# Writing a loop of expert tiles out in full, loading its owners sixteen at a time without a check, and taking weight pieces out of a layer norm

## The chip, the core and the metric

The kernel runs on one core of a Trainium2 chip. The metric is the time of one execution in microseconds (us), measured on the device. Three runs of the kernel before gave 878.8, 879.01 and 881.46 us; their median is 879.01 us.

## The reference, cut to what matters

Two layers are computed on 4096 tokens of 128 numbers: each is an attention and then a feed-forward of eight experts, every part added to its input. The change touches the first layer's feed-forward alone:

```python
xf = layernorm(x).reshape(-1, 128)                   # 4096 tokens
scores = softmax(xf @ gate_w.T + gate_b)             # 8 experts
top_w, top_idx = top_k(scores, 2)                    # shares, normed to 1
h = silu((xf @ gw.T + gb) * (xf @ uw.T + ub))        # per expert, hidden 408
y += share * (h @ dw.T + db)                         # its two experts per token
```

## The kernel before

The kernel is written engine by engine: in each stage every engine has its own list of instructions, run in order, and the engines meet at semaphores. A stage ends in a barrier of all engines. The stages are front (the first attention), route0, experts0, attend1, route1, experts1. PE is the matmul engine, DVE the vector engine, ACT the scalar engine, POOL the engine that issues the gathers of rows by index, SP the one that issues most other transfers.

**route0** normalises the 4096 tokens in eight groups of 512 (class Scores: DVE, POOL, PE and ACT work on a group in turn, and POOL's last operation on it, sc.low, lets SP write the group's rows to memory). PE turns the normed group (L839) and multiplies it by the gate (L847), DVE copies the scores out (L826). Then DVE alone makes the softmax and the top two (up to L1128, "chosen"); PE counts the chosen with two matmuls ("counted"), DVE works out each token's slot (L1137 to L1172), and PE inverts that list with 64 matmuls in two halves (L1055), for which ACT (L1096, L1099) and DVE (L1163 to L1169) make the operands. The result gives the rows to gather, and for each tile of 256 slots its owner, the expert whose weights it needs. There are 39 tiles (SLOT_TILES).

Meanwhile the weights of the eight experts are prepared: 24 pieces (up, gate and down of each), every one turned by PE (`turn`, L1018), copied to bf16 by ACT (`high`, L1065), subtracted from itself by PE (`cut`, L1027) and the rest copied by ACT again (`low`, L1070). SP loads an expert's three pieces into one of three staging buffers (`load`, L978 and L980); expert e can be loaded when the pieces of expert e-3 have been turned. Six pieces (EARLY) are put between the groups of the layer norm by `between`; up to COUNTED = 12 pieces come before PE waits for "chosen", up to NAMED = 20 before the inversion, and the last four behind it. While the norm runs the early pieces have two banks of their own; after it they use four, two of which the norm has left.

**experts0** runs 39 tiles through a pipeline over three steps: PE turns the gathered rows (L1296), one step later does gate and up (24 matmuls, L1309), one step later down (24 matmuls, L1321); ACT and DVE make the hidden layer in between, SP writes the result, POOL gathers up to eight tiles ahead and on every fourth tile also splits the second layer's weights into two bf16 parts (L1272 to L1276). The weights' address depends on the tile's owner, so PE, ACT and DVE each load owners from SBUF into registers, with a check of every value that it lies between 0 and 7. Seven steps stand written out, then a loop of two passes of sixteen steps, then two steps more. Each part loads its owners first: 7 values, 19 in each pass (sixteen and three from before), 3 at the end. `steps` builds this for every engine, SP's without owners.

The second layer's route1 uses the same class Scores with nothing between its groups.

Of the kernel before, what the change touches and what calls it, by code (L numbers as in the profile page):

```python
# [20 lines left out]
ds = bass.ds  # L21
# [37 lines left out]
def at_least(eng, sem, value):  # L59

    if not (isinstance(value, int) and value <= 0):
        eng.wait_ge(sem, value)


def rounds(eng, count, body):

    body(0)
    with eng.Fori(1, count) as it:
        body(it)


def groups(eng, step, peeled, tail):


    for s in range(peeled):
        step(s, s % 2)
    with eng.Fori(peeled // 2, GROUPS // 2) as it:
        for v in range(2):
            step(it * 2 + v, v)
    for s in range(GROUPS, GROUPS + tail):  # L80
        step(s, s % 2)
# [699 lines left out]
class Scores:  # L781
# [47 lines left out]
                    dve.tensor_copy(out, sc).then_inc(self.s_ready, 1)  # L829
        groups(dve, step, 4, 3)  # L830

    def tensor(self, pe, between=None):
        def step(s, v):

            if is_group(s):
                pe.wait_ge(self.ln.xn_ready, s + 1)
                at_least(pe, self.xt_copied, s - 1)
                for t in range(G):
                    last = pe.transpose(self.xt_ps[v][:, t * P:(t + 1) * P], self.ln.xn[v][:, t, :],  # L839
                                        self.T.identF[:, :])  # L840
                last.then_inc(self.xt_done, 1)
            if is_group(s - 1):
                g, w = s - 1, 1 - v
                pe.wait_ge(self.xt_copied, g + 1)
                at_least(pe, self.s_ready, g - 1)
                for t in range(G):
                    last = pe.matmul(self.s_ps[w][:, t * E:(t + 1) * E], self.xnT[w][:, t * P:(t + 1) * P],  # L847
                                     self.T.gateT[:, self.gate, :], start=True, stop=True)
                last.then_inc(self.s_done, 1)
        if between is None:  # L850
            groups(pe, step, 4, 1)
        else:
            for s in range(GROUPS + 1):
                step(s, s % 2)
                between(s)

    def scalar(self, act, between=None):
        def one(g, v):
            act.wait_ge(self.xt_done, g + 1)
            at_least(act, self.s_done, g - 1)  # L860
            act.copy(self.xnT[v][:, :], self.xt_ps[v][:, :]).then_inc(self.xt_copied, 1)
            act.copy(self.T.XHL[:, ds(g * G, G), 0, :], self.ln.xn[v][:, :, :]).then_inc(self.high, 1)

        def body(it):
            for v in range(2):
                one(2 * it + v, v)
        if between is None:
            rounds(act, GROUPS // 2, body)
        else:
            for g in range(GROUPS):  # L870
                one(g, g % 2)
                between(g)


class Chain:
# [28 lines left out]


STAGED = 3
EARLY, COUNTED, NAMED = 6, 12, 20


def gather_rows(pool, T, q):  # L910
# [8 lines left out]
def route0(nc, I, T):  # L919


    with ExitStack() as ctx:
# [31 lines left out]

        def weights(n, half):

            e, bank = n // 3, ring[2 + n % 2 if n < EARLY else n % 4]
            if n % 3 == 2:
                return T.WD[:, half, e, :], bank[0:R0, :]
            return (T.WU, T.WG)[n % 3][:, half, e, :], bank[:, 0:F0]  # L960
# [6 lines left out]
        with nc.Block() as block:  # L967
            @block.sync
            def _(sp):

                rows = T.rows_dram.rearrange("(n p) d -> p n d", p=P)

                def load(e):
                    v = e % STAGED
                    at_least(sp, w_turned, 3 * (e - STAGED + 1))
                    chunks = slice(e * C0, (e + 1) * C0)
                    for name, out in (("L0_ffn_up_w", up[v]), ("L0_ffn_gp_w", gp[v])):
                        sp.dma_start(out[:, :, :], I[name].rearrange("e (c r) d -> r (e c) d", r=R0)[:, chunks, :])\  # L978
                            .then_inc(w_in[v], 16)
                    sp.dma_start(down[v][:, :], I["L0_ffn_down_w"][e, :, :]).then_inc(w_in[v], 16)  # L980
                for e in range(STAGED):
                    load(e)
                for g in range(GROUPS):
                    sp.wait_ge(sc.low, g + 1)
                    sp.dma_start(rows[:, g * G:(g + 1) * G, :],
                                 T.XHL[:, g * G:(g + 1) * G, :, :].rearrange("p t a d -> p t (a d)")).then_inc(rows_out, 16)
                    if g == 6:
                        load(3)
                for e in range(4, E):
                    load(e)  # L990

            @block.gpsimd
# [9 lines left out]
            def _(pe):  # L1002
                def turn(n):
                    e = n // 3
                    v = e % STAGED
                    pe.wait_ge(w_in[v], 48 * (e // STAGED + 1))
                    if n < EARLY + 2:
                        at_least(pe, w_low, n - 1)
                    elif n < EARLY + 4:
                        pe.wait_ge(sc.xt_copied, GROUPS)  # L1010
                    else:
                        pe.wait_ge(w_low, n - 3)
                    for c in range(C0):
                        if n % 3 == 2:
                            out, src, eye = weights(n, 0)[1][:, c * P:(c + 1) * P], down[v][:, c * R0:(c + 1) * R0], P
                        else:
                            out, src, eye = weights(n, 0)[1][:, c * R0:(c + 1) * R0], (up, gp)[n % 3][v][:, c, :], R0
                        last = pe.matmul(out, src, T.identF[0:eye, 0:eye], start=(c == 0), stop=False, skip_group_check=True)  # L1018
                    last.then_inc(w_turned, 1)

                def cut(n):
                    pe.wait_ge(w_high, n + 1)
                    if n == 0:
                        pe.wait_ge(minus_set, 1)
                    high, bank = weights(n, 0)
                    rows = R0 if n % 3 == 2 else P
                    pe.matmul(bank, minus[0:rows, 0:rows], high, start=False, stop=True, skip_group_check=True).then_inc(w_cut, 1)  # L1027
# [5 lines left out]
                        if n > first:  # L1033
                            cut(n - 1)

                def between(s):
                    n = s - 3
                    if n >= 0:
                        turn(n)
                    if n >= 1:  # L1040
                        cut(n - 1)
                sc.tensor(pe, between)
                cut(EARLY - 1)
                split(EARLY, COUNTED)
                pe.wait_ge(chosen_ready, 1)
                m = chosen[:, :, :].rearrange("p e t -> p (e t)")
                pe.matmul(pre_ps[:, 0:E * TILES], T.before[:, :], m, start=True, stop=True)
# [13 lines left out]
            def _(act):  # L1061
# [14 lines left out]
                        if n > first:  # L1076
                            low(n - 1)

                def between(g):
                    n = g - 3  # L1080
                    if n >= 0:
                        high(n)
                    if n >= 1:
                        low(n - 1)
                sc.scalar(act, between)
                act.wait_ge(shifted_ready, 1)
                act.activation(PR[:, :, :], sc.SC[:, :, :], ACT.Exp).then_inc(exp_ready, 1)
                high(EARLY - 1)
                low(EARLY - 2)
                low(EARLY - 1)  # L1090
                split(EARLY, COUNTED)
                split(COUNTED, NAMED)

                def rows_named(k):
# [89 lines left out]
def experts0(nc, I, T):  # L1184


    with ExitStack() as ctx:
        a = Alloc(nc, ctx, "experts0")
        LAG = 5
        RING = AHEAD  # L1190
        BODY = 2 * RING
        SUB = ST // P
        HC = C0 // 2
        HW = HC * ST
# [22 lines left out]
        def live(p):  # L1217
            return not isinstance(p, int) or 0 <= p < SLOT_TILES

        def owners_from(eng, first, back, count):  # L1220

            _, values = nc.values_load_multi_w_load_instructions(
                T.owner[0:1, ds(first, count + back)], engines=[eng.engine], min_val=0, max_val=E - 1)
            return lambda n: values[n + back]

        HEAD, BACK = RING - 1, 3

        def steps(step, experts=True, tail=2):


            def run(eng):
                def some(first, back, count, start):
                    owner = owners_from(eng, first, back, count) if experts else None
                    for n in range(count):
                        step(start + n, (n if back == 0 else HEAD + n) % RING, lambda ago, n=n: owner(n - ago))
                some(0, 0, HEAD, 0)
                with eng.Fori(0, (SLOT_TILES - HEAD) // BODY) as it:
                    some(it * BODY + (HEAD - BACK), BACK, BODY, it * BODY + HEAD)
                if experts:
                    owner = owners_from(eng, SLOT_TILES - BACK, BACK, 0)  # L1240
                for n in range(tail):
                    step(SLOT_TILES + n, (SLOT_TILES + n) % RING, lambda ago, n=n: owner(n - ago))
            return run

        def one(ap):
# [769 lines left out]
```

## Time and profile before

| | |
|---|---|
| median of three runs | 879.01 us |
| the profiled execution's own time | 878.45 us |
| its span, first to last instruction | 876.5 us |
| route0, from DVE's first instruction to the stage's end | 241.3 to about 322 us |
| experts0 | about 322 to 531 us |
| PE, DVE, ACT, POOL busy over the span | 76%, 71%, 61%, 41% |

The profile is one execution. Times in it are counted from the span's start; 1.95 us of the execution lie outside the span. Busy time leaves out what an engine's sequencer does by itself (register loads, checks, jumps); an idle time whose end the profile cannot lay to another engine is marked "issue".

### The profile page before, as it was taken

The page shows a single profiled execution, that of the slowest core. Times are in us where ns is not written, and L with a number is a line of the kernel's source. Part 1 is how long each engine was busy: PE and PEld are TensorE (multiplying, and loading weights), DVE is VectorE, ACT ScalarE, POOL GpSimd, SP SyncE. Part 2 cuts the span into 40 slices and gives each one's busy share as a digit, 9 for nine tenths or more (in the row PEclk, how much of TensorE's full clock was granted, in tenths as well). Part 3 has the DMA queues.
Part 4 walks back from the last instruction along what each step waited for, and adds up shares of the span by engine and source line. Part 5 has one row for each costly group of instructions (what it writes and reads, how often), then busy time and mean ns, then how long its engine had stood idle before and what let it go on. Part 6 is the DMA issues. An engine that isn't in the chain of part 4 may idle for free. (4 is left out here: it accounts for less than half of the span.)

```text
span 876.5 us, 24912 instructions
## 1 busy us (share of the span) xinstructions
PE 664.1 (76%) x8097; PEld 567.0 (65%) x8098; DVE 622.9 (71%) x1732; ACT 532.0 (61%) x1065; POOL 363.2 (41%) x427
## 2 busy tenths in 40 slices
PE   5679999999679558699959991277657243999977
PEld 3459999999568448698958990255447121677665
DVE  7957777777585926588838881467758389699987
ACT  4647767767436727588838880154433089888863
POOL 6345555555361048887727104777507000000000
PEclk8879999999758878899979996678995555899999
DMA  7897799983054212342313212222100120000002
GB/s 200 106 118 111 111 112 109 112 109 33 0 142 121 65 46 78 83 111 75 89 37 73 45 32 64 57 72 66 43 1 0 27 76 0 1 0 0 0 26 72
DMA packets 78416, 57.53 MB, mean 66 GB/s; under 512 B 13824, under 2 KB 73632, under 8 KB 78208
## 3 DMA queue, kind: packets, MB, share of 16 engines
q1 hardware_dynamic: 71360, 42.65, 28.3%
q0 software_dynamic: 5824, 13.51, 6.3%
q8 instruction: 47, 0.77, 0.4%
q10 hardware_dynamic: 1152, 0.33, 0.2%
q14 instruction: 33, 0.27, 0.1%
HBM read 26.10 MB, written 9.39 MB: 40 GB/s over the span
## 5 line engine op out<-in xcount | busy, mean ns | idle before, releaser
L914 POOL DMA_INDIRECT part_xs<-rows_dram,part_source x78 | 81.3, 1043 | 84.2 <-DVEq L1181 41.6
L402 POOL TENSOR_TENSOR front_split<-front_probs,front_split 128x512 bf16<-128x512 f32 x64 | 72.9, 1159 | 81.4 <-ACT front_probs L661 81.4
L1337 ACT ACTIVATE experts_gated<-experts_g_ps,build_gb 102x256 f32<-102x256 f32 x156 | 64.9, 467 | 50.8 <-PE experts_g_ps L1309 49.1
L1429 POOL DMA_INDIRECT attend_rows<-ys_dram,build_slot x64 | 64.0, 999 | 68.3 <-POOLq L117 49.8
L1370 DVE SCALAR_TENSOR_TENSOR experts_z<-experts_u_ps,build_ub,experts_gated 102x256 f32<-102x256 f32 x156 | 67.6, 478 | 19.8 <-issue 9.2
L1321 PE MATMUL experts_y_ps<-part_WD,experts_hh 102*128 x936 | 63.0, 221 | 8.6 <-issue 6.7
L1309 PE MATMUL experts_g_ps<-experts_xt,part_WG 128*102 128x256 bf16 x468 | 67.8, 284 | 1.5 <-issue 1.3
L1309 PE MATMUL experts_u_ps<-experts_xt,part_WU 128*102 128x256 bf16 x468 | 66.1, 279 | 0.0
L1321 PEld LDWEIGHTS experts_y_ps<-part_WD,experts_hh 102*128 102x128 bf16 x936 | 56.7, 98 | 13.4 <-issue 10.8
L1362 DVE TENSOR_TENSOR experts_hh<-experts_hidden,experts_hh 102x512 bf16<-102x512 f32 x78 | 57.9, 782 | 3.0 <-ACT experts_hidden L1346 2.9
L658 ACT ACTIVATE front_split<-front_st 128x512 bf16<-128x512 f32 x64 | 38.4, 600 | 28.9 <-PE front_st L522 28.9
L1309 PEld LDWEIGHTS experts_g_ps<-experts_xt,part_WG 128*102 x468 | 53.8, 133 | 2.1 <-issue 1.9
L1309 PEld LDWEIGHTS experts_u_ps<-experts_xt,part_WU 128*102 x468 | 54.5, 130 | 0.1
L1343 ACT ACTIVATE experts_hh<-experts_z 102x512 bf16<-102x512 f32 x78 | 48.9, 627 | 8.6 <-DVE experts_z L1370 7.0
L1892 DVE TENSOR_TENSOR experts_hh<-experts_hidden,experts_hh 128x512 bf16<-128x512 f32 x64 | 44.3, 693 | 10.9 <-ACT experts_hh L1839 10.2
L1785 PE MATMUL experts_banks<-experts_XG,build_W 128*128 (+1 forms) x192 | 46.0, 392 | 5.8 <-DVE experts_XG L1871 5.8
L1828 ACT CAST experts_XG<-experts_banks 128x512 f32 (+1 forms) x16 | 38.3, 2510 | 19.9 <-PE experts_banks L1771 19.8
L651 ACT COPY front_scores<-front_st 128x512 f32<-128x512 f32 x64 | 37.7, 588 | 20.2 <-PE front_st L492 20.1
L1799 PEld LDWEIGHTS experts_banks<-build_W,experts_hh 128*128 128x128 bf16 x768 | 44.5, 98 | 6.7 <-issue 4.3
L1799 PE MATMUL experts_banks<-build_W,experts_hh 128*128 (+1 forms) x768 | 46.6, 219 | 2.3 <-DVE experts_Y L1887 2.3
L1346 ACT ACTIVATE experts_hidden<-experts_z 102x512 f32<-102x512 f32 x78 | 48.1, 617 | 0.0
L492 PE MATMUL front_st<-front_Q,front_Wrel 96*128 96x32 bf16 x1024 | 46.4, 193 | 0.0
(321 smaller groups left out, 1777.1 us busy)
## 6 DMA issues: line engine op xcount, KB each, us to landing
front_K<-front_k_planes SPq DMA_DIRECT2D x96, 128.0 KB, 4.9
front_Q<-front_q_planes SPq DMA_DIRECT2D x96, 64.0 KB, 4.8
ys_dram<-experts_ys SPq DMA_DIRECT2D x39, 128.0 KB
experts_w<-in_L_ffn_w_dram POOLq DMA_DIRECT2D x16, 256.0 KB, 3.6
front_scores<-in_ctx_dram SPq DMA_DIRECT2D x8, 256.0 KB, 4.9
build_X<-in_x_dram SPq DMA_DIRECT2D x8, 256.0 KB, 5.2
rows_dram<-build_XHL SPq DMA_DIRECT2D x8, 256.0 KB, 3.2
attend_cg<-build_ctxT SPq DMA_DIRECT2D x8, 256.0 KB, 2.4
```

The lines of the kernel that those rows point to most:

```text
L402: pool.tensor_tensor(by_half(split[w][:, 1, :], part), by_bank(probs[:, part, :]), by_half(split[w][:, 0, :], part), ALU.subtract).then_in ...
L492: last = pe.matmul(by_pair(u, part)[:, :, :, i:i + 2], Wrel[:, (part * SEQ // 2 + i) // 2, :, :].rearrange("r h j -> r (h j)"), q4[:, :, : ...
L914: pool.indirect_dma_start(T.xs[q % AHEAD][:, s, :], None, T.rows_dram[:, :], bass.IndirectOffsetOnAxis(ap=T.source[:, b:b + 1].bitcast(U32 ...
L1309: last = pe.matmul(ps[j][0:R0, c * ST:(c + 1) * ST], one(W[:, wh, ds(e, 1), cc * R0:(cc + 1) * R0]), xt[v][:, xh, :], start=(n == 0), stop ...
L1321: last = pe.matmul(y_ps[u][:, sub, :], hh[u][:, xh, c, sub * P:(sub + 1) * P], one(T.WD[:, wh, ds(e, 1), c * P:(c + 1) * P]), start=(c == ...
L1337: last = act.activation(gated[j][:, c * ST:(c + 1) * ST], g_ps[j][0:R0, c * ST:(c + 1) * ST], ACT.Identity, bias=one(T.gb[:, ds(e, 1), j * ...
L1343: act.activation(hh[v][:, 0, j * HC:(j + 1) * HC, :].rearrange("p c t -> p (c t)"), z[j][:, :], ACT.Silu).then_inc(high, 1)
L1346: act.activation(hidden[j][:, :], z[j][:, :], ACT.Silu).then_inc(silu_ready, 1)
L1362: dve.tensor_tensor(h[:, 1, :], hidden[j][:, :], h[:, 0, :], ALU.subtract).then_inc(low, 1)
L1370: last = dve.scalar_tensor_tensor(z[j][:, c * ST:(c + 1) * ST], u_ps[j][0:R0, c * ST:(c + 1) * ST], one(T.ub[:, ds(e, 1), j * HC + c:j * H ...
L1429: pool.indirect_dma_start(rows[g % 2][:, t, k, :], None, T.ys_dram[:, :], bass.IndirectOffsetOnAxis(ap=T.slot[:, k, g * G + t:g * G + t + ...
L1799: last = pe.matmul(bank[4 + w][:, m * P:(m + 1) * P], hh[w][:, xh, c, m * P:(m + 1) * P], flat2(T.W2[:, wh, ds(ee, 1), c * P:(c + 1) * P]) ...
```

## The change

In experts0, `steps` no longer makes a loop: all 39 steps and the two or five behind them are written out for PE, ACT, DVE and SP. Owners are loaded at steps 0, 16 and 32, up to sixteen values at once (16, 16 and 7), and their check is dropped. In route0, nothing stands between the groups of the layer norm any more: PE and ACT run it in the loop that route1 uses, and all 24 pieces come behind it. COUNTED goes from 12 to 8, so that 8 pieces stand before the wait for "chosen" and 12, where there were 8, between it and the inversion. All pieces use the four banks, and the fourth expert's load moves from behind the seventh group's row write to behind the eighth's.

```diff
@@ Scores.tensor, Scores.scalar
-        if between is None:
-            groups(pe, step, 4, 1)
-        else:
-            for s in range(GROUPS + 1):
-                step(s, s % 2)
-                between(s)
+        groups(pe, step, 4, 1)
...
-EARLY, COUNTED, NAMED = 6, 12, 20
+COUNTED, NAMED = 8, 20
@@ route0
-            e, bank = n // 3, ring[2 + n % 2 if n < EARLY else n % 4]
+            e, bank = n // 3, ring[n % 4]
...
-                    if g == 6:
-                        load(3)
-                for e in range(4, E):
+                for e in range(STAGED, E):
                     load(e)
...
-                    if n < EARLY + 2:
-                        at_least(pe, w_low, n - 1)
-                    elif n < EARLY + 4:
+                    if n < 2:
                         pe.wait_ge(sc.xt_copied, GROUPS)
-                    else:
-                        pe.wait_ge(w_low, n - 3)
+                    at_least(pe, w_low, n - 3)
...
-                sc.tensor(pe, between)
-                cut(EARLY - 1)
-                split(EARLY, COUNTED)
+                sc.tensor(pe)
+                split(0, COUNTED)
                 pe.wait_ge(chosen_ready, 1)
...
-                sc.scalar(act, between)
+                sc.scalar(act)
                 act.wait_ge(shifted_ready, 1)
                 act.activation(PR[:, :, :], sc.SC[:, :, :], ACT.Exp).then_inc(exp_ready, 1)
-                high(EARLY - 1)
-                low(EARLY - 2)
-                low(EARLY - 1)
-                split(EARLY, COUNTED)
+                split(0, COUNTED)
                 split(COUNTED, NAMED)
@@ experts0
-        def owners_from(eng, first, back, count):
+        OWNERS = 16
+
+        def owners_from(eng, first):
             _, values = nc.values_load_multi_w_load_instructions(
-                T.owner[0:1, ds(first, count + back)], engines=[eng.engine], min_val=0, max_val=E - 1)
-            return lambda n: values[n + back]
+                T.owner[0:1, first:min(first + OWNERS, SLOT_TILES)], engines=[eng.engine], min_val=0, max_val=E - 1,
+                skip_runtime_bounds_check_because="an owner counts the experts that begin at or below a tile, less one")
+            return values
...
-                some(0, 0, HEAD, 0)
-                with eng.Fori(0, (SLOT_TILES - HEAD) // BODY) as it:
-                    some(it * BODY + (HEAD - BACK), BACK, BODY, it * BODY + HEAD)
-                if experts:
-                    owner = owners_from(eng, SLOT_TILES - BACK, BACK, 0)
-                for n in range(tail):
-                    step(SLOT_TILES + n, (SLOT_TILES + n) % RING, lambda ago, n=n: owner(n - ago))
+                owner = {}
+                for n in range(SLOT_TILES + tail):
+                    if experts and n % OWNERS == 0 and n < SLOT_TILES:
+                        for i, value in enumerate(owners_from(eng, n)):
+                            owner[n + i] = value
+                    step(n, n % RING, lambda ago, n=n: owner[n - ago])
+                    if experts:
+                        owner.pop(n - 2, None)
```

## Rows read from the trace of the kernel before

**Rows 1.** Busy time of each engine in the stretch of experts0; PEclk the granted clock.

```profile
322.00:531.00 209.00, 176.75 (x2028) 170.75 (x2028) 150.94 (x312) 149.38 (x313) 121.01 (x122) 0.93 0.28 69
```

**Rows 2.** PE in time order where the loop is entered: start, us, in brackets idle.

```profile
363.82 0.60 PE L1296 MATMUL experts_xt_ps<-build_identB,part_xs 128*128 128x128 bf16 x4 [6.91 <-issue]
...
369.80 0.39 PE L1296 MATMUL experts_xt_ps<-build_identB,part_xs 128*128 128x128 bf16 x4
...
374.02 0.39 PE L1296 MATMUL experts_xt_ps<-build_identB,part_xs 128*128 128x128 bf16 x4
```

**Rows 3.** PE in time order where the loop jumps back for its second pass.

```profile
448.96 0.61 PE L1296 MATMUL experts_xt_ps<-build_identB,part_xs 128*128 128x128 bf16 x4 [11.21 <-issue]
...
455.04 0.39 PE L1296 MATMUL experts_xt_ps<-build_identB,part_xs 128*128 128x128 bf16 x4
```

**Rows 4.** PE in time order behind the loop, first matmuls of the written-out end.

```profile
522.24 0.85 PE L1309 MATMUL experts_g_ps<-experts_xt,part_WG 128*102 128x256 bf16 x6 [1.31 <-issue]
```

**Rows 5.** All engines in time order at the start of experts0.

```profile
322.42 0.59 POOL L1264 DMA_DIRECT2D experts_w<-in_L_ffn_w_dram  x1 [2.53 <-POOLq L967]
...
325.35 1.03 PE L1296 MATMUL experts_xt_ps<-build_identB,part_xs 128*128 128x128 bf16 x8 [7.15 <-issue]
```

**Rows 6.** Busy time in two stretches behind the loop's entry; PEclk third from the end.

```profile
364.00:367.00 3.00, 3.00 (x18) 2.94 (x17) 1.63 (x3) 0.84 (x2) 2.39 (x3) 0.50 0.18 48
369.00:374.00 5.00, 5.00 (x70) 4.97 (x68) 4.38 (x10) 4.64 (x11) 4.08 (x5) 1.00 0.30 79
```

**Rows 7.** PE in time order, the step in which POOL splits weights (391.71 to 397.17).

```profile
391.71 0.39 PE L1296 MATMUL experts_xt_ps<-build_identB,part_xs 128*128 128x128 bf16 x4
...
397.17 0.39 PE L1296 MATMUL experts_xt_ps<-build_identB,part_xs 128*128 128x128 bf16 x4
```

**Rows 8.** Who POOL waited for in the first pass (365 to 437): total, times, longest.

```profile
POOL part_xs L914 <- PE experts_xt_ps L1296: 5.2, 6, 1.7
```

**Rows 9.** All engines in time order, route0's layer norm: first and last of DVE.

```profile
241.96 0.87 DVE L141 BATCH_NORM_STATS2 route_ln_stats<-build_X 128x6 f32<-128x128 f32 x4
...
273.50 0.19 DVE L826 TENSOR_TENSOR route_SC<-route_s_ps,build_gb 128x32 f32<-128x32 f32 x1 [1.74 <-PE route_s_ps L847]
```

**Rows 10.** All engines in time order, route1's layer norm: first and last of DVE.

```profile
655.36 0.87 DVE L141 BATCH_NORM_STATS2 route_ln_stats<-build_X 128x6 f32<-128x128 f32 x4
...
682.61 0.19 DVE L829 COPY route_SC<-route_s_ps 128x32 f32<-128x32 f32 x1 [1.51 <-PE route_s_ps L847]
```

**Rows 11.** Route0 in time order: turns of pieces 0, 6 and 11, "chosen", and the counts' copy.

```profile
255.99 2.01 PE L1018 MATMUL route_ring<-build_identF,route_up 102*128 102x102 f32 x8
...
276.07 1.11 PE L1018 MATMUL route_ring<-build_identF,route_up 102*128 102x102 f32 x8
...
281.26 1.03 PE L1018 MATMUL route_ring<-build_identF,route_down 128*102 128x128 f32 x8
...
281.42 1.28 DVE L1128 TENSOR_TENSOR route_chosen<-route_one 128x256 bf16<-128x256 f32 x1
...
283.88 0.42 DVE L1137 COPY route_tot<-route_tot_ps 128x256 f32<-128x256 f32 x1
```

**Rows 12.** Route0 in time order: loads of experts 5 and 6, and the first use of 5.

```profile
279.15 0.27 SPq L978 DMA_DIRECT2D route_up<-in_L_ffn_up_w_dram  x1
...
283.25 0.32 SPq L978 DMA_DIRECT2D route_up<-in_L_ffn_up_w_dram  x1
...
287.64 1.14 PE L1018 MATMUL route_ring<-build_identF,route_up 102*128 102x102 f32 x8 [1.00 <-DMA route_down<-in_L_ffn_down_w_dram]
```

**Rows 13.** Route0 in time order: the inversion's operands and its two halves.

```profile
295.38 2.38 ACT L1096 ACTIVATE route_named<-build_W,build_iotaP 128x2496 bf16<-128x2496 bf16 x1
...
302.89 3.85 PE L1055 MATMUL route_tot_ps<-route_named,build_W 128*128 128x156 bf16 x32 [7.94 <-ACT route_named L1099]
...
306.38 2.75 DVE L1169 TENSOR_TENSOR route_named<-build_W,route_blocks 128x2496 bf16<-128x2496 bf16 x1
...
309.23 3.97 PE L1055 MATMUL route_tot_ps<-route_named,build_W 128*128 128x156 bf16 x32 [2.49 <-issue]
```

More of the change, by code:

```diff
@@ L830, in vector, with tensor @@
         groups(dve, step, 4, 3)
-    def tensor(self, pe, between=None):
+    def tensor(self, pe):
         def step(s, v):
@@ L849, in step, with scalar @@
                 last.then_inc(self.s_done, 1)
-        if between is None:
-            groups(pe, step, 4, 1)
-        else:
-            for s in range(GROUPS + 1):
-                step(s, s % 2)
-                between(s)
[L857 to L862, printed above, removed]
+        groups(pe, step, 4, 1)
+    def scalar(self, act):
         def body(it):
             for v in range(2):
-                one(2 * it + v, v)
-        if between is None:
-            rounds(act, GROUPS // 2, body)
-        else:
-            for g in range(GROUPS):
-                one(g, g % 2)
-                between(g)
+                g = 2 * it + v
+                act.wait_ge(self.xt_done, g + 1)
+                at_least(act, self.s_done, g - 1)
+                act.copy(self.xnT[v][:, :], self.xt_ps[v][:, :]).then_inc(self.xt_copied, 1)
+                act.copy(self.T.XHL[:, ds(g * G, G), 0, :], self.ln.xn[v][:, :, :]).then_inc(self.high, 1)
+        rounds(act, GROUPS // 2, body)
 class Chain:
@@ L1006, in turn @@
                     pe.wait_ge(w_in[v], 48 * (e // STAGED + 1))
-                    if n < EARLY + 2:
-                        at_least(pe, w_low, n - 1)
-                    elif n < EARLY + 4:
+                    if n < 2:
                         pe.wait_ge(sc.xt_copied, GROUPS)
-                    else:
-                        pe.wait_ge(w_low, n - 3)
+                    at_least(pe, w_low, n - 3)
                     for c in range(C0):
@@ L1034, in split @@
                             cut(n - 1)
[L1036 to L1041, printed above, removed]
-                sc.tensor(pe, between)
-                cut(EARLY - 1)
-                split(EARLY, COUNTED)
+                sc.tensor(pe)
+                split(0, COUNTED)
                 pe.wait_ge(chosen_ready, 1)
@@ L1077, in split @@
                             low(n - 1)
[L1079 to L1084, printed above, removed]
-                sc.scalar(act, between)
+                sc.scalar(act)
                 act.wait_ge(shifted_ready, 1)
                 act.activation(PR[:, :, :], sc.SC[:, :, :], ACT.Exp).then_inc(exp_ready, 1)
-                high(EARLY - 1)
-                low(EARLY - 2)
-                low(EARLY - 1)
-                split(EARLY, COUNTED)
+                split(0, COUNTED)
                 split(COUNTED, NAMED)
@@ L1190, in experts0 @@
         RING = AHEAD
-        BODY = 2 * RING
         SUB = ST // P
@@ L1218, in live @@
             return not isinstance(p, int) or 0 <= p < SLOT_TILES
-        def owners_from(eng, first, back, count):
+        OWNERS = 16
+        def owners_from(eng, first):
             _, values = nc.values_load_multi_w_load_instructions(
-                T.owner[0:1, ds(first, count + back)], engines=[eng.engine], min_val=0, max_val=E - 1)
-            return lambda n: values[n + back]
-        HEAD, BACK = RING - 1, 3
+                T.owner[0:1, first:min(first + OWNERS, SLOT_TILES)], engines=[eng.engine], min_val=0, max_val=E - 1,
+                skip_runtime_bounds_check_because="an owner counts the experts that begin at or below a tile, less one")
+            return values
         def steps(step, experts=True, tail=2):
             def run(eng):
[L1232 to L1235, printed above, removed]
-                some(0, 0, HEAD, 0)
-                with eng.Fori(0, (SLOT_TILES - HEAD) // BODY) as it:
-                    some(it * BODY + (HEAD - BACK), BACK, BODY, it * BODY + HEAD)
-                if experts:
-                    owner = owners_from(eng, SLOT_TILES - BACK, BACK, 0)
-                for n in range(tail):
-                    step(SLOT_TILES + n, (SLOT_TILES + n) % RING, lambda ago, n=n: owner(n - ago))
+                owner = {}
[6 more added lines that the diff above has]
+                        owner.pop(n - 2, None)
             return run
```

## The prediction, made before the change was run

> **What bounds the kernel now.** I read the busy times by stage first, then PE in order of time through experts0, then the waits, and last all engines through route0. In experts0 PE is busy for 176.75 of 209 us at a mean granted clock of 0.93 [rows 1], more than DVE (150.94) or ACT (149.38), so the stage goes at PE's pace, and what PE idles there is lost. In order of time the steps follow each other without idle, one every 4.22 us (369.80 to 374.02) [rows 2], but for three places at which PE waits for nothing that another engine does. They are exactly where owners are loaded: 6.91 us at the loop's entry [rows 2], 11.21 us where it jumps back [rows 3], 1.31 us behind it [rows 4]. A fourth lies at the stage's start: POOL begins at 322.42, PE only at 325.35, 2.93 us later, though the first rows were gathered long before [rows 5].
>
> The chain of waits as the page prints it reaches back only to the second layer, so for route0 I follow the order of time: layer norm on all engines, then DVE alone from the scores to "chosen" and on to the inversion's operands, then PE's inversion.
>
> **The price of an owner.** 3 values cost 1.31 us of PE's idle time, 19 cost 6.91, so a checked value costs (6.91 - 1.31) / 16 = 0.35 us and a load 0.26 us besides [rows 2, 4]. The start fits: 7 x 0.35 = 2.45 of the 2.93 us [rows 5]. The second pass loads 19 values too and idles 4.30 us longer, 11.21 against 6.91: that is the jump back [rows 2, 3].
>
> How the 0.35 divides between load and check no row shows. Bounds: an unchecked value costs nothing (all of it is the check) or 0.35 (the check is free). PE passes 138 weight loads and matmuls in 5.00 us, 0.036 us each [rows 6]; a comparison with two bounds is a few instructions, so I put it at three or four of these, 0.13, and take 0.22 for the bare load. The Trainium skill (Runtime: NRT & Kernel Launch, Instruction fetch mechanics) says that a sequencer's load costs about 0.2 us for each register, many at once included; no row here shows it, and by 0.20 the sum below would be 1 us lower. It speaks against the reading that sixteen at once cost as one.
>
> **Experts0, what goes.** The three idle times: 6.91 + 11.21 + 1.31 = 19.43 us. Behind the two long ones PE starts at half its granted clock (0.50 in 364 to 367, 1.00 in 369 to 374) [rows 6], and the next step takes 5.98 us behind the entry and 6.08 behind the jump, against 4.22: 1.76 + 1.86 = 3.62 [rows 2, 3]. Together 23.05 us.
>
> **What comes.** At step 0 sixteen values in place of seven: 16 x 0.22 - 7 x 0.35 = 1.07. At step 16: 0.26 + 16 x 0.22 = 3.78, and again a cold step, 1.8: 5.58. At step 32 seven values: 0.26 + 1.54 = 1.80, and half a cold step, 0.9, as an idle time so short may or may not cost the clock: 2.70. POOL's split of weights slows DVE and ACT in every fourth step, 5.46 us against 4.22 [rows 7]; one of the eight splits now falls into the entry's idle time, and needs 1.24 of its own. Together 10.59 us, net -12.46. At the bounds: with free loads 1.24 + 0.26 + 0.26 - 2.45 = -0.7, net -23.7; with 0.35 per value 3.15 + 7.66 + 4.5 + 1.24 = 16.6, net -6.5.
>
> Three other edits I cost at nothing. Waits that take their value from the loop's register become constants; PE hides it, as its matmuls already follow without idle. The loads on DVE and ACT run beside PE's, as now: DVE's copy waits for PE's first turn at both long stalls; were PE's load quicker than theirs, the rest of theirs would show. And POOL waits for PE 5.2 us in 72 [rows 8], so it has room for the 4 us that PE stays away less in each 18.
>
> **Route0.** From the first statistics to the last scores the norm takes 31.73 us (241.96 to 273.69) [rows 9]. Route1 runs the same class with nothing between, and in the loops that route0 now gets: 27.44 (655.36 to 682.80) [rows 10]. So the norm ends 4.29 us sooner, at 269.4, and "chosen", 9.01 us later (282.70 less 273.69) [rows 9, 11], at 278.4.
>
> But the pieces that filled the norm are owed later. PE comes out of the norm at half clock (in route1 it never leaves it), so the first two turns cost 2.0 us each, as the first does now, and then 1.04 each (276.07 to 281.26 for five) [rows 11]: piece 7 is turned from 269.2 + 4.0 + 5 x 1.04 = 278.4. From the last turn to the counts' copy it is now 2.62 us (281.26 to 283.88) [rows 11], so the copy comes at 281.0 in place of 283.88. DVE, ready at 279.6, waits 1.4 us for it; 2.9 of the 4.29 are left.
>
> Then the weights. The fourth expert's load needs piece 2 turned, about 274.3, behind SP's last row write; loads follow each other at 4.10 us and land 8.49 us after their issue [rows 12]. The sixth expert's load waits for piece 8, which stands behind the counts, 282.1; the seventh's follows at 286.3 and lands at 294.8. Pieces 18 and 19 and ACT's copies take 3.6 more: ACT is free for the inversion's operands at 298.4, where it is at 295.38 now, 3.0 later. From there to the first half it is 7.51 us (295.38 to 302.89) [rows 13]: PE starts at 305.9, and ends this half at 309.8. DVE's operand for the second half is ready at 306.2 (309.13 less 2.9), so that half now follows without a pause, on a warm clock about 2.0 to 2.3 in place of 3.97 (an estimate, half of it): 312.1, where it now ends at 313.20. Route0 gives 1.1 us; bounds are +3 (ACT's delay in full, the second half cold and pieces slower) and -4.3 (all of the norm's gain). The last four pieces, the gathers, the barrier and all stages after experts0 move along unchanged.
>
> **The sum.** -12.46 - 1.1 = -13.6: 878.45 - 13.6 = 864.9 for the profiled execution, which lies 0.56 below the median of 879.01. I predict 865 us.
>
> **Rivals.**
> - The load is the price, the check nearly free (or not really dropped): 0.35 per value. Net -6.5, with route0 between -1.1 and +2: 871 to 875. For it: nothing shows the check by itself. Against: it would have to cost less than any instruction of PE [rows 6].
> - Sixteen values cost about as much as one: loads at their 0.26. Net -22.5 to -23.7, with route0 -1.1 to -4.3: 851 to 856. For it: the 0.26 besides the values is small. Against: only a check of 0.3 us leaves room for it.
> - Slower: written-out code arrives too slowly. PE's list for the stage grows from 25 written steps to 41, all run once, and each must be fetched. The point from which it decides is the gain of 13.6 us over the 32 steps that were in the loop, 0.43 us a step; at 0.5 a step the time is 881. Against: the first pass of the loop is code run for the first time too, and its steps take 4.22 us [rows 2] like the second's 4.2. The Trainium skill (the same section) says that engines prefetch only in sequence and that a taken branch outside of the fetched part stalls; by that rule, with which the 4.30 us at the jump agree, written-out code is the better case.
> - The pieces come later than I have it: PE's clock stays at half through all eight (2.56 us each with its cut in place of 1.04): the counts come 9 us later, and the kernel ends at 870 to 875. Against: behind the loop's entry dense matmuls bring the full clock back within about 4 us [rows 2, 6].
>
> **Chances.** Forecast 0.50, load as the price 0.22, loads nearly free 0.18, slow fetch 0.06, pieces late 0.04. The forecast's own range is 860 to 870. The range of 854 to 873 us leaves out the lower part of the third case, the upper part of the second and the fetch: under 2 in 10. A change under 0.3% (2.6 us) can't be told from none. Faster: the forecast, the second and third case and most of the last, 0.93; of the slow fetch and the rest 0.04 slower and 0.03 same.
>
> **What would show it.** PE's idle at the 17th tile's turn should be near 3.8 us and at the 33rd near 1.8, with no 11 us left anywhere in experts0; PE's first turn some 4 us behind POOL's first transfer; the steps between at 4.2. In route0 the last score copy 27.4 us behind the first statistics, the counts' copy late by 1 to 2 us on DVE, ACT's operand behind the weights at about 298, and the inversion's end near 312. I am wrong if the idle times at steps 16 and 32 give another price per value than 0.22, if steps get longer than 4.3, or if the inversion ends behind 314.

## The result, and the profile after

The changed kernel takes 852.65 us, the median of four runs (851.98 to 853.2); the kernel before took 879.25 us beside it. The ratio is 0.9692, with a 95% interval of 0.9674 to 0.971. Forecast were 865 us and a range of 854 to 873: the sign was right, the size only half, and the time lies just below the range.

The profiled execution took 851.98 us, its span is 850.0. Against 878.45 and 876.5 that is 26.47 us less. To place them I take four marks from both traces: DVE's first statistics of route0, POOL's first transfer of experts0, the end of DVE's last copy there, and the first statistics of route1.

| stretch | before | after | difference |
|---|---|---|---|
| up to the first statistics (its code is unchanged) | 241.96 | 240.33 | -1.63 |
| from there to POOL's first transfer (route0) | 80.46 | 78.86 | -1.60 |
| from there to the last copy of experts0 | 208.49 | 183.44 | -25.05 |
| from there to the end | 345.59 | 347.37 | +1.78 |

The first and the last line are scatter: in the profiles of the kernels below, with the same code in these stretches, the first statistics come between 239.93 and 241.91 us, and the last stretch takes 344.97 to 349.11. So experts0 gave 25.05 of the 26.47.

PE's turns of tiles in experts0, in time order (start, duration, engine, line, idle time in brackets), answer to [rows 2, 3]. L1260 is what was L1296. Ahead of them POOL's first transfer, which answers to [rows 5]:

```profile
319.19 0.58 POOL L1228 DMA_DIRECT2D experts_w<-in_L_ffn_w_dram  x1 [2.46 <-POOLq L955]
320.12 1.01 PE L1260 MATMUL experts_xt_ps<-build_identB,part_xs 128*128 128x128 bf16 x8 [5.06 <-issue]
...
351.20 0.39 PE L1260 MATMUL experts_xt_ps<-build_identB,part_xs 128*128 128x128 bf16 x4
355.39 0.39 PE L1260 MATMUL experts_xt_ps<-build_identB,part_xs 128*128 128x128 bf16 x4
...
392.28 0.38 PE L1260 MATMUL experts_xt_ps<-build_identB,part_xs 128*128 128x128 bf16 x4 [0.46 <-issue]
396.65 0.39 PE L1260 MATMUL experts_xt_ps<-build_identB,part_xs 128*128 128x128 bf16 x4
...
423.76 0.39 PE L1260 MATMUL experts_xt_ps<-build_identB,part_xs 128*128 128x128 bf16 x4
...
464.21 0.38 PE L1260 MATMUL experts_xt_ps<-build_identB,part_xs 128*128 128x128 bf16 x4 [0.33 <-issue]
468.66 0.39 PE L1260 MATMUL experts_xt_ps<-build_identB,part_xs 128*128 128x128 bf16 x4
```

Where the loop was entered and where it jumped back nothing is to be seen any more (351.20 to 355.39 is a plain step of 4.19, and the turn at 423.76, where the jump was, has no idle time ahead of it). A load of sixteen owners leaves 0.46 us of idle time, one of seven 0.33. The turn behind each comes 4.37 and 4.45 us later, at a granted clock of 1.00 in both steps, so no cold step, that is, none at half clock, follows. PE's first turn stands 0.93 us behind POOL's first transfer, where it stood 2.93.

The busy times say the same. The stretch is laid around experts0 as that of [rows 1] is. The columns are those of [rows 1]: PE, weight loads, DVE, ACT, POOL, the granted clock, the DMA share, GB/s.

```profile
318.77:502.72 183.95, 173.66 (x2028) 167.16 (x2028) 151.42 (x312) 149.48 (x313) 121.39 (x122) 0.97 0.31 79
```

PE does the same work (2028 matmuls), in 173.66 against 176.75 us (less, as fewer steps run at half clock: 0.97 against 0.93), in a stretch 25.05 us shorter; DVE's 151.42 and ACT's 149.48 are those of before.

Route0 in time order answers to [rows 9, 11, 13]:

```profile
240.33 0.87 DVE L141 BATCH_NORM_STATS2 route_ln_stats<-build_X 128x6 f32<-128x128 f32 x4
...
266.96 2.01 PE L1001 MATMUL route_xt_ps<-build_identF,route_up 102*128 102x102 f32 x8
267.15 0.19 DVE L826 TENSOR_TENSOR route_SC<-route_s_ps,build_gb 128x32 f32<-128x32 f32 x1 [1.51 <-PE route_s_ps L847]
268.77 1.91 PE L1001 MATMUL route_xt_ps<-build_identF,route_gp 102*128 102x102 f32 x8
...
270.81 1.91 PE L1001 MATMUL route_ring<-build_identF,route_down 128*102 128x128 f32 x8
272.86 1.12 PE L1001 MATMUL route_ring<-build_identF,route_up 102*128 102x102 f32 x8
...
279.43 0.42 DVE L1104 COPY route_tot<-route_tot_ps 128x256 f32<-128x256 f32 x1 [1.82 <-PE route_tot_ps L1024]
...
296.55 2.38 ACT L1063 ACTIVATE route_named<-build_W,build_iotaP 128x2496 bf16<-128x2496 bf16 x1
...
304.06 6.00 PE L1031 MATMUL route_tot_ps<-route_named,build_W 128*128 128x156 bf16 x64 [7.94 <-ACT route_named L1066]
310.09 0.24 DVE L1145 COPY route_source_f<-route_tot_ps 128x78 f32<-128x78 f32 x1 [4.08 <-PE route_tot_ps L1031]
```

The norm ends 27.01 us behind its first statistics (267.34 less 240.33), where it took 31.73. Then the pieces are owed: three turns at half clock (2.01, 1.91, 1.91), the fourth at 1.12; DVE waits 1.82 us for the counts; ACT comes to the inversion's operands 56.22 us behind the first statistics, 2.80 later than before. The inversion runs through in 6.00 us, and is over at 69.7 us where it was at 71.2.

### The profile page after: what moved, and what is told of

Its sections match the earlier page's. It is cut to its first block and busy times, and to the rows that moved or that the text cites. A ratio compares the mean times of both kernels' runs of the same rounds, so it can differ in the third digit from the quotient of the medians.

```text
span 850.0 us, 24247 instructions
## 1 busy us (share of the span) xinstructions
PE 661.9 (78%) x8082; PEld 568.2 (67%) x8097; DVE 623.4 (73%) x1731; ACT 531.0 (62%) x1064; POOL 363.2 (43%) x427
## 5 line engine op out<-in xcount | busy, mean ns | idle before, releaser
L1273 PE MATMUL experts_g_ps<-experts_xt,part_WG 128*102 128x256 bf16 x468 | 65.4, 277 | 0.2 <-DVE experts_xt L1320 0.2
L1273 PEld LDWEIGHTS experts_g_ps<-experts_xt,part_WG 128*102 x468 | 51.5, 128 | 0.7 <-issue 0.6
L1749 PE MATMUL experts_banks<-experts_XG,build_W 128*128 (+1 forms) x177 | 41.8, 387 | 6.9 <-DVE experts_XG L1835 6.2
```

The lines of the kernel that those rows point to most:

```text
L1273: last = pe.matmul(ps[j][0:R0, c * ST:(c + 1) * ST], one(W[:, wh, ds(e, 1), cc * R0:(cc + 1) * R0]), xt[v][:, xh, :], start=(n == 0), stop ...
L1749: last = pe.matmul(bank[c][:, :], flat2(T.W1[:, wh, ds(e, 1), c * P:(c + 1) * P]), flat3(XG[xh][:, ds(e, 1), 32 * j:32 * j + 32, :]), star ...
```

## The experiments

**The check put back.** Written out, sixteen at a time, but checked: it prices the check by itself.

```diff
-                T.owner[...], min_val=0, max_val=E - 1, skip_runtime_bounds_check_because="...")
+                T.owner[...], min_val=0, max_val=E - 1)
```

> The changed kernel with the check of the owners put back; the code stays written out, sixteen at a time. Theory A (the check is nearly the whole 0.35 us of a value): PE idles 16 x 0.33 + 0.46 = 5.7 us at the 17th tile's turn, 7 x 0.33 + 0.33 = 2.6 at the 33rd, and its first turn comes 16 x 0.33 = 5.3 us later; with a cold step of 1.8 and half of one, 0.9, the time is 852.65 + 5.3 + 5.3 + 2.3 + 2.7 = 868 us. Theory B (it was the loop whose entry and jump cost, not the check): idle times stay at 0.5 and 0.3, the time at 853. The predicted split (0.22 load, 0.13 check) would give 39 x 0.13 = 5.1 more: 858.

Measured: 866.55 us, 0.9863 of before (0.9811 to 0.9915). In the order of time:

```profile
319.13 0.58 POOL L1227 DMA_DIRECT2D experts_w<-in_L_ffn_w_dram  x1 [2.48 <-POOLq L955]
324.67 1.03 PE L1259 MATMUL experts_xt_ps<-build_identB,part_xs 128*128 128x128 bf16 x8 [9.69 <-issue]
...
401.31 0.58 PE L1259 MATMUL experts_xt_ps<-build_identB,part_xs 128*128 128x128 bf16 x4 [5.15 <-issue]
407.69 0.39 PE L1259 MATMUL experts_xt_ps<-build_identB,part_xs 128*128 128x128 bf16 x4
...
477.14 0.38 PE L1259 MATMUL experts_xt_ps<-build_identB,part_xs 128*128 128x128 bf16 x4 [2.40 <-issue]
483.08 0.39 PE L1259 MATMUL experts_xt_ps<-build_identB,part_xs 128*128 128x128 bf16 x4
```

At the 17th turn (5.15 - 0.46) / 16 = 0.293 us for each check, at the 33rd (2.40 - 0.33) / 7 = 0.296, at the start (5.54 - 0.93) / 16 = 0.288. Three places give one price, 0.29 to 0.30. Behind both idle times the granted clock is 0.50 and 0.57 for 3 us, and the next turn comes 6.38 and 5.94 us later: both cost a cold step, the second a whole one where I had put half. Theory A holds, theory B falls, and so does the predicted split.

**The check alone dropped.** The kernel before, loop and route0 and all, without the check: it prices the loop by itself.

```diff
-                T.owner[0:1, ds(first, count + back)], ..., max_val=E - 1)
+                T.owner[0:1, ds(first, count + back)], ..., max_val=E - 1, skip_runtime_bounds_check_because="...")
```

> The kernel before with its loop, its three sizes of load (7, 19, 3) and its route0, and the check alone dropped. Theory A: PE's idle time at the loop's entry falls from 6.91 to about 0.5, at the jump back from 11.21 to 4.8 (4.3 are the jump), behind the loop from 1.31 to 0.3, and PE's first turn comes 2.0 us sooner; the cold step at the entry (1.76) goes, that at the jump stays: 879.25 - 6.4 - 1.8 - 6.4 - 1.0 - 2.0 = 861.7 us. Theory B: the idle times stay near 6.9 and 11.2, the time at 877 to 879.

Measured: 870.53 us, 0.9889 (0.9828 to 0.9949), but from 864.74 to 872.92. Entry, jump back and end of the loop:

```profile
361.44 0.40 PE L1297 MATMUL experts_xt_ps<-build_identB,part_xs 128*128 128x128 bf16 x4 [1.45 <-issue]
...
440.04 0.61 PE L1297 MATMUL experts_xt_ps<-build_identB,part_xs 128*128 128x128 bf16 x4 [5.44 <-issue]
...
512.74 0.85 PE L1310 MATMUL experts_g_ps<-experts_xt,part_WG 128*102 128x256 bf16 x6 [0.36 <-issue]
```

6.91 became 1.45, 11.21 became 5.44, 1.31 became 0.36: by 19, 19 and 3 values that is 0.29, 0.30 and 0.32 each, nearly the same price. The jump still costs 3.99 us more than the entry (4.30 before). The stage takes 193.92 us, 14.57 less than before; the checked one written out takes 198.75, 9.74 less. So the check is the larger half and the loop the smaller. Dropping the loop besides gives 10.48 more (193.92 to 183.44), which with the 14.57 makes the 25.05. The 9.74 hold some 2.6 us of checks too (an estimate, 9 x 0.29), as the loop loads 48 values in all and the written-out code 39. The profiled execution took 870.73 us, 9.0 more than theory A's 861.7: 7.0 of it are route0's (87.45 against 80.46), told below, and 3.0 the stage's (193.92 against 208.49 less 17.6).

**A loop half as long, unchecked.** What does the jump cost?

```diff
-        BODY = 2 * RING
+        BODY = RING
```

> As the kernel before with the check dropped, but with a loop of four passes of eight tiles in place of two of sixteen: half the code in the body, eleven owners a load. Theory A (the jump back costs because the start of the body must be fetched anew, whatever its length): PE idles 4.0 us more at each of the three jumps than at the entry (5.4 against 1.45), 8 us more in all than with one jump, and a cold step each. Theory B (the jump is dear because the body of sixteen is too long to be kept): with half the body the three jumps cost clearly less than 4.0 each, near the entry's 1.45.

Measured: one execution, 869.11 us. The entry and the three jumps:

```profile
362.20 0.39 PE L1297 MATMUL experts_xt_ps<-build_identB,part_xs 128*128 128x128 bf16 x4 [0.98 <-issue]
...
399.71 0.39 PE L1297 MATMUL experts_xt_ps<-build_identB,part_xs 128*128 128x128 bf16 x4 [1.23 <-issue]
...
437.63 0.60 PE L1297 MATMUL experts_xt_ps<-build_identB,part_xs 128*128 128x128 bf16 x4 [1.24 <-issue]
...
476.36 0.39 PE L1297 MATMUL experts_xt_ps<-build_identB,part_xs 128*128 128x128 bf16 x4 [1.15 <-issue]
```

Each jump costs 0.17 to 0.26 us over the entry, not 4.0: theory B. A jump over a body of sixteen tiles is dear, over one of eight it is nearly free.

The DMA queues show more. The profile names a queue that brings instructions; its lines give transfers, MB and share. First the loop of sixteen, in its second pass (440.04 to 508.03) and in the idle time at its jump (434.60 to 440.04):

```profile
q8 instruction: 8, 0.13, 0.9%
...
q8 instruction: 2, 0.03, 2.1%
```

Then the loop of eight, in its first pass (362.20 to 399.71), and all queues that moved anything in the other three (399.71 to 506.34):

```profile
q8 instruction: 4, 0.07, 0.7%
...
q0 software_dynamic: 1715, 4.18, 19.3%
q1 hardware_dynamic: 6256, 3.02, 9.8%
```

The loop of sixteen has its code brought anew in the second pass, and PE stands still while the first of it comes; that of eight has it brought once. That these transfers are PE's own code is read from where they fall; the profile does not name the engine. The Trainium skill (Runtime: NRT & Kernel Launch, Instruction fetch mechanics) says that a taken branch stalls if its target isn't in the part of the code just fetched; these two runs agree. At which length between eight and sixteen tiles it begins wasn't tried. The stage takes 190.58 us here, still 7.14 more than written out; the four idle times above make 4.60 of that.

**Each load twice.** It prices a bare load.

```diff
+                        owners_from(eng, n)
                         for i, value in enumerate(owners_from(eng, n)):
```

> The changed kernel with every load of owners done twice in a row, the second one's values used. With a bare value at 0.01 us and a load at 0.25 to 0.3 besides, PE's idle time at the 17th tile's turn goes from 0.46 to 0.7 to 0.9 us and at the 33rd from 0.33 to 0.6 to 0.7. With the bare value at 0.22, as predicted, it would be 3.5 more at the 17th (about 4) and 1.5 more at the 33rd. No change at either would mean that PE idles there for another reason than the load.

Measured: one execution, 856.96 us.

```profile
394.39 0.38 PE L1261 MATMUL experts_xt_ps<-build_identB,part_xs 128*128 128x128 bf16 x4 [0.60 <-issue]
...
466.73 0.38 PE L1261 MATMUL experts_xt_ps<-build_identB,part_xs 128*128 128x128 bf16 x4 [0.48 <-issue]
```

The second load of sixteen adds 0.14 us (0.60 less 0.46), that of seven 0.15, and at the start it adds nothing (0.91 against 0.93). So a load repeated at once costs the same at both sizes, less than 0.01 us a value. This is what the forecast's 0.22 stood for. The Trainium skill (the same section) gives some 0.2 us for each register that a TENSOR_LOAD fills, many at once included; for this load from SBUF the measurement differs, and decides.

A first load shows more. Without the check, the loops' loads of 19, 11 and 3 values leave 1.45, 0.98 and 0.36 us of idle time, 0.06 to 0.08 a value, which fits the 0.35 of before less 0.29 for the check. Written out, sixteen and seven leave 0.46 and 0.33, 0.014 a value. So a bare value costs from under 0.01 to 0.08 us by its place, far below 0.22 in each; what makes the places differ isn't shown.

**Loads of four and of eight.** Is a load's price fixed? The edit for eight is the same with an 8.

```diff
-        OWNERS = 16
+        OWNERS = 4
```

> The changed kernel with the owners loaded four at a time, ten loads in place of three. If a load has a fixed price of about 0.3 us and its values are nearly free, PE idles 0.3 us at each of nine turns (the 5th, 9th, ... 37th tile), 2.7 in all where it was 0.79: the time is 2 us longer, some 854.5. If values are what costs (0.46 / 16 = 0.03 each), each load costs 0.1 and the sum stays near 1. With 0.22 a value, as predicted, 0.26 + 0.88 = 1.14 at each of the nine, 10 us.

> The changed kernel with owners loaded eight at a time (five loads: 8, 8, 8, 8, 7). Theory A (what a load costs PE grows with its values from a point between 4 and 7 on, 0 for four, 0.33 for seven, 0.46 for sixteen): 0.33 to 0.36 us of idle time at each of the 9th, 17th, 25th and 33rd tile's turn, 1.4 in all. Theory B (what shows in the kernel with sixteen is the place, not the size: the 17th and 33rd turn would cost the same for any load): nothing at the 9th and 25th, and 0.3 to 0.46 at the 17th and 33rd.

Measured: one execution each, 848.37 and 853.02 us. With four, PE shows no idle time at any of the nine turns; this is the 17th, which with sixteen stood behind 0.46:

```profile
390.74 0.39 PE L1260 MATMUL experts_xt_ps<-build_identB,part_xs 128*128 128x128 bf16 x4
```

With eight only one of the four turns shows an idle time, the 33rd, with 0.32. Both theories of that run fall: a load of eight is free at the 9th, 17th and 25th turn, one of seven is not at the 33rd. What hides a small load, and what still shows at the start (0.93 us with sixteen, 0.41 with eight, 0.15 with four, but 0.92 with the loop's unchecked seven), these runs do not settle. It is less than 2 us in all.

**Each half of the change alone.** First the old route0 with the new experts0, then the new route0 with the old experts0; and on a second chip the whole change unaltered, with the first of the two beside it. The core of each edit, the first against the changed kernel, the second too:

```diff
-COUNTED, NAMED = 8, 20
+EARLY, COUNTED, NAMED = 6, 12, 20
...
-                sc.tensor(pe)
-                split(0, COUNTED)
+                sc.tensor(pe, between)
+                cut(EARLY - 1)
+                split(EARLY, COUNTED)
```

```diff
-                for n in range(SLOT_TILES + tail):
...
+                some(0, 0, HEAD, 0)
+                with eng.Fori(0, (SLOT_TILES - HEAD) // BODY) as it:
+                    some(it * BODY + (HEAD - BACK), BACK, BODY, it * BODY + HEAD)
```

> The route0 of before with the experts0 of after. If route0's part is worth what the two traces show, 1.6 us (79.55 against 81.16 for the stage), the time is 852.65 + 1.6 = 854.3 us. The rival: route0's part is worth nothing and the 1.6 us are scatter between two executions, 852.7. As predicted (1.1): 853.8.

> The route0 of after with the experts0 of before. By the traces 879.25 - 1.6 = 877.6 us, as predicted 878.1, by the rival 879.2. In the trace the last score copy is 27.0 us behind the first statistics where it was 31.7, ACT's first operand 56.2 behind them where it was 53.4, and the stage's end 1.5 us sooner.

> The changed kernel unaltered, on the same chip as the three beside it: 852.65 us if this chip is like the first, and the ratio to the kernel before 0.969.

> The route0 of before with the experts0 of after, now on one chip with the changed kernel. Theory A (PE sets the pace of the old layer norm, so its length hangs on when the clock rises there, which differs between executions: 31.7 us in two profiles, 36.1 in two others; the new one takes 27.0 in all): the time scatters over some 5 us and its median is 2 to 6 us above the changed kernel's. Theory B (route0's part is the 1.6 us of the two first profiles): 1.6 us above, with the same scatter.

Measured: experts0 alone 858.12 us (854.86 to 862.11), ratio 0.9767 (0.9723 to 0.9812). Route0 alone 877.72, ratio 0.997 (0.994 to 1.0). On the other chip, the whole change 855.35 (853.07 to 858.54), ratio 0.9722 (0.9679 to 0.9765), experts0 alone 855.19 (853.46 to 862.34), ratio 0.9728 (0.9681 to 0.9776). There the two are the same: neither 1.6 nor 2 to 6 us between their medians. So the 1.6 us of the two first profiles are not borne out by the medians, and theory A's 2 to 6 us on that chip neither; on the first chip the ratios (0.9767, and 0.9692 for the whole change) lie further apart than their intervals, which would be some 6.6 us (an estimate, 0.0075 of 879), but the changed kernel did not run beside it there. What the new route0 is worth stays open.

The profiles show the scatter. Route0, from the first statistics to POOL's first transfer, takes 78.86, 78.91, 78.84, 79.06 and 80.37 us in the changed kernel, the checked one, route0 alone, each load twice and the changed one again. Where the owners are loaded by four or eight it takes 80.33, 78.77 and 79.46. Old route0 takes 80.46, 80.39 and 80.33, but 87.45 and 87.52 in the two loop kernels without the check. The 80.37 is one inversion that runs at a clock of 0.50 for its first 5.6 us: 7.33 us in place of 6.00.

```profile
304.12 7.33 PE L1031 MATMUL route_tot_ps<-route_named,build_W 128*128 128x156 bf16 x64 [7.94 <-ACT route_named L1066]
```

The 87.45 is the clock too. Busy times of two stretches in the old norm, PE first, its granted clock third from the end; first the loop without a check, where the norm takes 36.13 us, then experts0 alone, where it takes 31.68:

```profile
262.00:267.00 5.00, 5.00 (x26) 4.83 (x24) 1.31 (x5) 2.41 (x5) 1.21 (x2) 0.50 0.17 53
267.00:272.00 5.00, 5.00 (x24) 4.80 (x24) 0.19 (x1) 2.46 (x6) 1.15 (x1) 0.50 0.23 61
```

```profile
262.00:267.00 5.00, 5.00 (x24) 4.72 (x23) 2.13 (x9) 2.22 (x5) 2.37 (x3) 0.50 0.19 59
267.00:272.00 5.00, 5.00 (x40) 4.93 (x39) 0.53 (x3) 3.86 (x8) 1.16 (x1) 0.86 0.29 86
```

PE is busy without a break in both (5.00 of 5.00 us), at the lower level of 1.2 GHz (0.50); in the one it rises in the second stretch, in the other not before the norm ends. With the pieces between its groups the norm goes at PE's pace, so it hangs on that moment. Both profiles in which it comes late are of the loop without a check, whose route0 is the same text; whether that has a part in it wasn't tried. Without pieces between its groups the norm took 26.99 to 27.02 us in all nine profiles that have it so.

**A better kernel.** Owners by four, timed; then also 17 pieces in place of 20 ahead of the inversion, as ACT came 2.80 us late to its operands.

```diff
-        OWNERS = 16
+        OWNERS = 4
...
-COUNTED, NAMED = 8, 20
+COUNTED, NAMED = 8, 17
```

> The changed kernel with owners loaded four at a time, timed. From the profile of its first run (PE's first turn 0.8 us sooner behind POOL's, no idle time at any of the ten loads, the stage 2.9 us shorter, of which some is scatter of the clock): 1.6 to 2.9 us below the changed kernel on the same chip. If the shorter time was scatter alone: equal within 1 us.

> Owners four at a time, and 17 pieces in place of 20 ahead of the inversion. ACT is then free for the inversion's operands some 3 us sooner; the first half starts 3 us sooner, the second waits for DVE's operand (ready 64.3 us behind the first statistics), so the inversion ends some 2.3 us sooner, and so does the stage, if the seven pieces behind it (1.04 us each, 7.3 us) stay within POOL's gathers and the barrier. 2.2 us below the kernel with owners by four. Rival: the seven pieces end later than the gathers and set the end of the stage; no gain or a loss of up to 1 us.

Measured, beside the 855.35 of the changed kernel: 850.15 us (848.91 to 851.87) with owners by four, ratio to before 0.9662 (0.9621 to 0.9703), and 848.46 (845.95 to 850.18) with both, ratio 0.9635 (0.9594 to 0.9675). In the last:

```profile
293.55 2.38 ACT L1063 ACTIVATE route_named<-build_W,build_iotaP 128x2496 bf16<-128x2496 bf16 x1
...
301.06 4.32 PE L1031 MATMUL route_tot_ps<-route_named,build_W 128*128 128x156 bf16 x32 [7.94 <-ACT route_named L1066]
306.33 2.35 PE L1031 MATMUL route_tot_ps<-route_named,build_W 128*128 128x156 bf16 x32 [0.95 <-issue]
```

ACT starts 51.85 us behind the first statistics in place of 55.85 (owners by four), the last cast of the inversion's result begins at 67.57 in place of 70.15, and the stage ends 2.21 us sooner (76.56 against 78.77), as worked out; the medians lie 1.69 apart, but the intervals overlap, so the timing alone doesn't show this step. Those of both steps together and of the changed kernel (0.9594 to 0.9675, 0.9679 to 0.9765) do not. The seven pieces behind the inversion stay hidden: PE is done with them 1.55 us before its first turn. Of the 5.2 us between the medians with owners by four, the profiles place at most 2.94 in experts0 (180.50, 182.72 and, with 17 pieces, 183.47, against 183.44 and 183.46). In the third one step goes at a mean clock of 0.71 and takes 5.85 us. Where the rest lies stays open.

## Why the prediction was wrong

**What bounds the kernel, and what goes: right.** Experts0 went at PE's pace, the three idle times were owners' loads and the jump, and all 23.05 us of them and their cold steps went.

**What comes: wrong, by one step.** "I put it at three or four of these, 0.13, and take 0.22 for the bare load" failed. I priced a check with the pace at which PE passes matmuls [rows 6]; it costs 0.29 to 0.32, and the bare value from under 0.01 to 0.08. The terms built on it, with what the trace gives:

| term | predicted | measured |
|---|---|---|
| step 0 | +1.07 | -2.00 (0.93 less 2.93) |
| step 16 | +5.58 | +0.64 (0.46, and 4.37 less 4.19) |
| step 32 | +2.70 | +0.59 (0.33, and 4.45 less 4.19) |
| POOL's split, and all else | +1.24 | -1.23 (the rest to -25.05) |
| experts0 | -12.46 | -25.05 |

The first three differ by 10.12 us, of 12.59 that were missed in all. The cold step at step 16 fell with the idle time that should have caused it. In the last line an edit that I had costed at nothing gave something: plain steps inside the loop alternate between 4.19 and 4.26 us (4.19 and 4.23 without the check), written out they take 4.18 or 4.19, checked or not. What of the line is this and what the split's was not measured apart. By this line experts0 passed even the bound for loads that cost nothing, -23.7.

**Sixteen cost about as much as one: this rival came nearest**, with 851 to 856 us. It asked for a check of 0.3 us, and had loads of 0.26 where 0.46 and 0.33 were measured. It had 0.18. The 0.2 us a register of the Trainium skill (Runtime: NRT & Kernel Launch, Instruction fetch mechanics), which I set against it, is not what these loads cost, and the one fact for it, the small rest of 0.26 us a load, was a row of this kernel. The range cut off the lower three of its five us, where the time came out. Spread evenly over what each case stated, the range left out nearer 0.28 of the chances than "under 2 in 10" (0.11 of this rival, 0.11 of the load as the price, 0.06 of the fetch). **The load is the price** fell with the first experiment. **Code arrives too slowly** fell too: steps of 4.18 us in code that runs once. **The pieces come late** by three turns in half clock in place of two, not by eight.

**Route0: the mechanism right.** The last score copy was due at 27.4 us behind the first statistics and came at 27.01; the counts' copy due at 39.04, came at 39.10; ACT's operand due at 56.4, came at 56.22; the inversion's end due at 70.1, came at 69.7, without the pause. The stage gave 1.6 us in this profile where 1.1 was forecast; timed alone its ratio is 0.997 (0.994 to 1.0), which can't be told from either, or from nothing.

## What to carry to other kernels

A price per item read from two rows (0.35 us a value) is safe; how it divides between two operations is not, as long as no row shows one of them alone. Then the range has to reach both ends, and a price taken from another kind of instruction is no reason to favour the middle. Where values from memory steer the addresses of the engine that sets the pace, look first at the check that comes with each of them, then at how long the loop's body is, and try fewer values a load.

## What the runs showed of the hardware

- A range check of a value in a register costs PE 0.29 to 0.32 us in each of the six places where it was measured; loading sixteen such values from SBUF a second time costs 0.14, as much as loading seven (0.15).
- The jump back of a loop of sixteen tiles costs PE 4.0 to 4.3 us of idle time, that of eight tiles 0.2 to 0.3. The instruction queue makes eight transfers in the longer loop's second pass, none in the shorter one's last three.
- 41 steps written out run no slower than a loop: 4.18 or 4.19 us a step.
- In the same text of route0, with PE busy without a break, its granted clock stayed at 0.50 up to the norm's end in two profiles and rose before it in three; a stage that goes at PE's pace takes that on as 4.4 us in the norm (36.13 less 31.73) and 7.0 in the stage.
